# Class token's values as rows behind the last scores, and products of zeros in the waits of the front, in a vision-transformer layer

**Profiler page.** How to read it: one execution, slowest core, us unless ns; L and a number is a source line. 1 busy time by engine, 2 the same in 40 slices (tenths; PEclk the granted TensorE clock), 3 DMA queues, 4 the chain that set the end, 5 groups by cost and what they waited for, 6 DMA issues and landing times.

```text
span 121.4 us, 2189 instructions; the slowest of 8 cores (118.2 to 121.4 us)
## 1 busy us (share of the span) xinstructions
PE 104.9 (86%) x731; PEld 82.0 (68%) x731; DVE 91.4 (75%) x262; ACT 63.4 (52%) x178; POOL 35.8 (30%) x89
## 2 busy tenths in 40 slices
PE   6935969679999999997949899987998999979590
PEld 6924749547888787884414896786987898734360
DVE  0036958876056999899978769899999689889971
ACT  4009300073227788768759489594596273153840
POOL 3003522500060000023300045778758423112300
PEclk9998599555799999999999999999999999999998
DMA  4898998999940145454455300000000000000011
GB/s 122 195 285 258 323 315 283 328 255 283 348 192 0 13 161 162 136 150 151 140 191 171 114 5 0 3 0 3 5 0 0 0 8 0 0 0 0 0 46 46
DMA packets 6093, 14.25 MB, mean 117 GB/s; under 512 B 705, under 2 KB 2370, under 8 KB 5442
## 3 DMA queue, kind: packets, MB, share of 16 engines
q1 hardware_dynamic: 5810, 13.85, 37.0%
q10 hardware_dynamic: 272, 0.26, 0.7%
HBM read 9.65 MB, written 0.26 MB: 82 GB/s over the span
## 4 chain that ended last, share of the span: by engine, by line
PE 56%; DVE 17%; DMA 9%; ACT 6%; issue 4%; POOL 4%; SPq 1%; DVEq 0%; ACTq 0%; POOLq 0%
PE big L609 8%; PE big L535 8%; PE small L535 7%; PE big L560 6%; DMA staged<-in_mask_t 5%; DMA pg<-pst 4%; PE small L714 3%; PE big L667 2%; PE big L489 2%; PE small L667 2%; PE big L494 2%; PE small L695 2%; DVE mx L1226 2%; DVE pst L1209 2%; PE big L767 2%
## 5 line engine op out<-in xcount | busy, mean ns | idle before, releaser
L609 PE MATMUL big<-w_mix,pg 128*128 128x128 f32 x128 | 15.9, 279 | 1.7 <-DVE an L1317 1.1
L609 PEld LDWEIGHTS big<-w_mix,pg 128*128 128x128 f32 x128 | 14.9, 192 | 3.4 <-DVE an L1317 1.7
L882 ACT ACTIVATE pst<-big,nb 128x256 f32<-128x256 f32 x32 | 14.6, 468 | 0.0
L913 ACT ACTIVATE sqb<-big 128x512 f32<-128x512 f32 x16 | 9.4, 590 | 6.3 <-PE big L609 6.2
L1262 DVE TENSOR_REDUCE var<-sqb 128x32 f32<-128x512 f32 x16 | 10.5, 680 | 1.9 <-ACT sqb L913 1.7
L1226 DVE TENSOR_REDUCE mx<-big 128x4 f32<-128x1024 f32 x8 | 9.8, 1223 | 2.3 <-PE big L560 2.1
L1317 DVE TENSOR_TENSOR an<-big,rstd 128x512 f32<-128x512 f32 x16 | 10.4, 684 | 0.8 <-POOL rstd L1566 0.8
L535 PE MATMUL big<-xnt,w_qk 128*128 128x257 f32 x32 | 9.8, 456 | 0.7 <-ACT xnt L855 0.5
L560 PE MATMUL big<-qk_flat 64*128 64x256 f32 x64 | 9.1, 401 | 0.7 <-ACT pst L882 0.7
L1504 POOL TENSOR_TENSOR k_diag<-qk_flat,mix_in 128x2 f32<-128x2 f32 x8 | 1.6, 204 | 26.4 <-ACT qk_flat L861 26.4
L535 PE MATMUL small<-xnt,w_qk 128*128 128x257 f32 x32 | 9.1, 433 | 0.0
(11 more groups left out here) (253 smaller groups left out, 238.6 us busy)
## 6 DMA issues: line engine op xcount, KB each, us to landing
pg<-pst SPq DMA_DIRECT2D x12, 256.0 KB
w_qk<-in_w_qk SPq DMA_DIRECT2D x2, 1024.0 KB, 13.1
w_v<-in_w_v SPq DMA_DIRECT2D x1, 1024.0 KB, 10.2
staged<-in_gate_t SPq DMA_DIRECT2D x1, 1024.0 KB, 15.7
staged<-in_up_t SPq DMA_DIRECT2D x1, 1024.0 KB, 8.0
staged<-in_down_t SPq DMA_DIRECT2D x1, 1024.0 KB, 14.6
w_out<-in_w_out SPq DMA_DIRECT2D x1, 1024.0 KB, 16.4
pg<-pst SPq DMA_DIRECT2D x6, 128.0 KB
```

The lines of the kernel that those rows point to most:

```text
L609: last = mm(mix_place(n)[:, i * P:(i + 1) * P], pg[:, quarter * GB + i, j], w_mix[:], start=True, stop=True)
L882: last = A(pst_h[:, h % (2 * SLOTS), it * T:(it + 1) * T], big[p % 2][:, (j * TT + it) * T:(j * TT + it + 1) * T], ACT.Exp, bias=nb[:, h, ...
L913: A(sqb[:, n % DEPTH, :], mix_place(n)[:, :], ACT.Square, scale=0.5).then_inc(*act_mix.one(("sq", n)))
```

**Starting point.**

- median of 3 runs: 124.76 us (123.19 to 131.09)
- the profiled execution's own time: 123.58 us
- span of its slowest core: 121.4 us (all cores: 118.2 to 121.4)
- mean granted TensorE clock of the cores: 0.941 to 0.971
- busy, share of the span: PE 86%, DVE 75%, ACT 52%, POOL 30%
- TensorE between 7.2 and 10.5 us: idle, next product released by ACT kv L834
- TensorE from the end of `num` to `h`: idle from about 16.0 to 17.0 us
- `h` done; second transposes start: 18.94 us; 24.76 us
- L816: 8 bfloat16 products of 512 columns: 1.9 us busy
- L587: 16 records, 32 columns of weights each, 257 columns: 1.07 us

**Reference program.**

```
# x: (8, 64, 256, 4), one image per core; token mixing (a windowed attention-free transformer), float32
q, k, v = proj(Wq), proj(Wk), proj(Wv)                # (256 tokens, 256)
ew = exp(w_bias * local_mask); ek = exp(k)
num = einsum('ts,nsd->ntd', ew, ek * v)
den = einsum('ts,nsd->ntd', ew, ek)
y = sigmoid(q) * num / den
h = layernorm(y @ out_w + out_b + flatten(x)) * ln_g + ln_b

h = concat([cls_tok, h])                              # 257 tokens
q, k, v = split(layernorm(h) @ w_qkv)                 # 16 heads of 64
attn = softmax(q k^T * 64**-0.5)
attn = einsum('bhij,hg->bgij', attn, reattn_w)        # heads mixed
attn = (attn - mean over heads) * rsqrt(var over heads + 1e-3) * ln_gamma + ln_beta
h = h + (attn v) @ w_out + b_out

# feed-forward with 8-bit activations and ternary weights
h = h + bitlinear(silu(bitlinear(ln(h), w_gate)) * bitlinear(ln(h), w_up), w_down)
```

**Change tried.** Seven float32 products of ones at the start become seven bfloat16 products of 512 columns, on a buffer that VectorE sets to zero first. Such products are also put behind the first projections (5), behind `num` (6), behind `h` (20) and behind each of the two pairs of transposes (1 each). The one-column products for the class token's values leave the front. Instead, behind the last scores, eight products write them as 32 rows for each of four groups of columns; VectorE copies these to SBUF ahead of `quantise(0)`; behind mixing step 2 TensorE turns the wanted row of each group back into columns; and VectorE runs `class_value` in mixing step 0 of its own loop. Mixing step 3 waits for the copy, since it uses the same bank.

```diff
@@ -36,6 +36,7 @@
 AW = T + 2
 CQ, ONE = P, P + 1
 WARM = 7
+WARM_KEYS, WARM_GATE, WARM_NORM, WARM_TURN = 5, 6, 20, 1
 KEEP = 8
 SCRATCH = 1024
 POOL_PAIRS = (5, 6)
@@ -48,6 +49,9 @@
 TWO = 2
 SCALED_AT = (10, 12, 13)
 CLASS_VAR = 2
+CLASS_V = 2
+VROW_MIX = 3
+CLASS_VB = 0
 CLASS_ACT = {1: ["cx", "cln", "cex"], 2: ["qln", "qex"]}
 CLASS_POOL = {1: ["qx", "cyy"], 2: ["cw", "qyy", "qw"], 4: ["cb"]}
 CLASS_DVE = {6: ["qn3", "cn3"], 7: ["qa", "ca"]}
@@ -252,6 +256,7 @@
 
         outt = xn[:].rearrange("p t m -> p (t m)")[:, 0:MC * (P + 1)].rearrange("p (c l) -> p c l", c=MC)
         h3 = sb("h3", [P, TT + 1, M])
+        v_rows = h3[:, 0, :]
 
 
         w_sum = sb("w_sum", [P, 3])
@@ -287,7 +292,8 @@
         pckt_ps = bank6[:, 0:T]
         bank4, bank5 = big[2][:, 0:512], big[2][:, 512:1024]
         xnt_ps = [b[:, 0:MC * P].rearrange("p (c l) -> p c l", c=MC) for b in (bank4, bank5)]
-        vc_ps = big[0][:, 0:HP]
+        vrow_ps = big[1][:, 512:512 + M]
+        vc_ps = bank6[:, 400:400 + HP]
         z_ps = bank7[:, 0:M]
         total_ps = [projected[TOTAL_AT % 2][:, 392:392 + 2], bank6[:, 384:385]]
         values_ps = {(0, 0): bank6, (0, 1): bank7, (1, 0): bank4, (1, 1): bank7}
@@ -333,7 +339,7 @@
         row, first, second = TT, 0, 1
         pe_mixer = stage("pe_mixer", [("kv", 0), ("kv", 1), "q", ("den", 0), ("den", 1), "num", ("h", 0), ("h", 1), ("xt", 0), ("xt", 1)])
         act_mixer = stage("act_mixer", ["ew", ("ek", 0), ("ek", 1), "tanh", "ln", "x", ("xnt", 0), ("xnt", 1)])
-        dve_setup = stage("dve_setup", ["ones", "neg", "eps", "round", "pos", "ve0", "hbq", "wb", "cst", "cag", "cve", "xc"])
+        dve_setup = stage("dve_setup", ["zeros", "ones", "neg", "eps", "round", "pos", "ve0", "hbq", "wb", "cst", "cag", "cve", "xc"])
         pool_bias = stage("pool_bias", ["h2", "cls"])
         pool_setup = stage("pool_setup", ["qd", "vbt", "pck", "wm"])
         dve_mixer = stage("dve_mixer", [("kv", 0), ("kv", 1), ("ekv", 0), ("ekv", 1)]
@@ -343,8 +349,8 @@
                           + [("n2", tt) for tt in tiles])
         pool_mixer = stage("pool_mixer", ["sig", "res", "sx", "crs"] + [("rs", tt) for tt in tiles] + [("rs2", tt) for tt in tiles])
 
-        pe_cls = stage("pe_cls", ["v", "z"])
-        dve_cls = stage("dve_cls", ["vg", "vb", "vbt"])
+        pe_cls = stage("pe_cls", ["rows", "v", "z"])
+        dve_cls = stage("dve_cls", ["rows", "vg", "vb", "vbt"])
         act_cls = stage("act_cls", ["z"])
         pe_quant = stage("pe_quant", [("total", k) for k in range(2)])
         act_quant = stage("act_quant", [("abs", 0), ("abs", 2)])
@@ -467,10 +473,12 @@
             mm = nc.tensor.matmul
 
 
-            pe.wait_ge(*dve_setup.at("ones"))
-            for _ in range(WARM):
-                mm(big[1][:, 0:P], ones[:], ones[:], start=True, stop=True)
-
+            pe.wait_ge(*dve_setup.at("zeros"))
+            def warm(times, to):
+                for _ in range(times):
+                    mm(to[:, 0:512], w_up[:, 0, 0:P], w_up[:, 0, 0:512], start=True, stop=True)
+
+            warm(WARM, big[1])
 
             pe.wait_ge(s_in, 16)
             for st in tiles:
@@ -482,6 +490,7 @@
                 last = mm(bank6[:, c * T:(c + 1) * T], w_q_tok, xt[:, c, :], start=True, stop=True)
             last.then_inc(*pe_mixer.one("q"))
 
+            warm(WARM_KEYS, big[1])
             pe.wait_ge(*act_mixer.at("ew"))
             pe.wait_ge(*act_mixer.at(("ek", 1)))
             for c in range(MC):
@@ -494,6 +503,7 @@
                     last = mm(num_ps[c], kv[:, st, c, 1, :], ew_t[:, st, :], start=(st == 0), stop=(st == TT - 1))
             last.then_inc(*pe_mixer.one("num"))
 
+            warm(WARM_GATE, big[0])
             pe.wait_ge(s_mix, 16)
             pe.wait_ge(*dve_mixer.at(("y", MC - 1)))
             for tt in tiles:
@@ -502,13 +512,7 @@
                               start=(c == 0), stop=(c == MC - 1))
                 last.then_inc(*pe_mixer.one(("h", tt)))
 
-            pe.wait_ge(s_wv, 16)
-            pe.wait_ge(*dve_setup.at("xc"))
-            for p in pairs:
-                for c in range(MC):
-                    last = mm(vc_ps[:, p:p + 1], w_v[:, c, p * P:(p + 1) * P], xnt[:, c, T:TK],
-                              start=(c == 0), stop=(c == MC - 1))
-            last.then_inc(*pe_cls.one("v"))
+            warm(WARM_NORM, big[0])
 
             def turn_tokens(tt):
 
@@ -519,6 +523,7 @@
 
             for tt in tiles:
                 turn_tokens(tt)
+                warm(WARM_TURN, big[0])
 
 
             def qk(p):
@@ -551,8 +556,6 @@
                 last.then_inc(*pe_score.one(("sck", p)))
                 if p >= 2:
                     pe.wait_ge(*act_score.at(("e", p - 2, 1)))
-                elif p == 0:
-                    pe.wait_ge(*dve_cls.at("vb"))
                 for it in tiles:
                     for j in range(2):
 
@@ -571,6 +574,8 @@
 
 
             def values(tt, hf):
+                if (tt, hf) == (0, 0):
+                    pe.wait_ge(s_wv, 16)
                 if (tt, hf) == (1, 1):
 
                     pe.wait_ge(*act_mix.at("cln"))
@@ -601,6 +606,8 @@
                     pe.wait_ge(*dve_wmix.at("mix"))
                 else:
 
+                    if n == VROW_MIX:
+                        pe.wait_ge(*dve_cls.at("rows"))
                     pe.wait_ge(*(act_score.at(("e", HP - 1, 1)) if n < 4 else act_v.at((1, 0)) if n == 4 else act_score.at("eq")))
                 if n == NMIX // TT:
                     pe.wait_ge(s_last[1], 16 * 4)
@@ -610,6 +617,24 @@
                               start=True, stop=True)
                 last.then_inc(*pe_mix.one(("m", n)))
 
+            def class_value_rows():
+
+                pe.wait_ge(*act_score.at(("e", HP - 1, 1)))
+                for c in range(MC):
+                    for g in range(CLS_GROUPS):
+                        last = mm(vrow_ps[class_rows(g), :], xnt[:, c, TK - CLS_ROWS:TK], w_v[:, c, g * M:(g + 1) * M],
+                                  start=(c == 0), stop=(c == MC - 1))
+                last.then_inc(*pe_cls.one("rows"))
+
+            def class_value_columns():
+
+                pe.wait_ge(*dve_cls.at("rows"))
+                pe.wait_ge(*act_class_mix.at("cs"))
+                for a in range(2):
+                    last = mm(vc_ps[:, a:HP:2], v_rows[:, a * P:(a + 1) * P], ident[:, CLS_ROWS - 1:P:CLS_ROWS],
+                              start=True, stop=True)
+                last.then_inc(*pe_cls.one("v"))
+
             def turn_class_key():
 
                 pe.wait_ge(*dve_score.at(("pck", HP - 1, 1)))
@@ -645,11 +670,14 @@
                               start=(p < CLS_GROUPS), stop=(p >= HP - CLS_GROUPS))
                 last.then_inc(*pe_cls.one("z"))
 
+            class_value_rows()
             turn_class_key()
             values(1, 0)
             mix_class()
             for n in mixes[:NMIX - 2]:
                 mix_heads(n)
+                if n == CLASS_V:
+                    class_value_columns()
                 if n == CLASS_VAR:
                     class_variance()
                     total_of_down()
@@ -1026,6 +1054,7 @@
             V = nc.vector
 
 
+            V.memset(w_up[:, 0, 0:512], 0.0).then_inc(*dve_setup.one("zeros"))
             V.memset(ones[:], 1.0).then_inc(*dve_setup.one("ones"))
             V.memset(neg_half[:], -0.5).then_inc(*dve_setup.one("neg"))
             V.memset(eps_re[:], EPS_RE).then_inc(*dve_setup.one("eps"))
@@ -1139,7 +1168,6 @@
                 dve.wait_ge(*pool_mixer.at(("rs2", tt)))
                 V.tensor_scalar(xn[:, tt, :], h2[:, tt, :], mv_a[:, tt, 0:1], rs_a[:, tt:tt + 1], ALU.subtract, ALU.mult)\
                     .then_inc(*dve_mixer.one(("n2", tt)))
-            class_value()
 
             def absolute_sum():
 
@@ -1251,6 +1279,8 @@
             dve.wait_ge(*dve_score.at("pckt"))
             dve.wait_ge(*dve_score.at("pq"))
             V.tensor_copy(pckt[:, CQ:CQ + 1], pq[:, T:TK]).then_inc(*dve_score.one("pcc"))
+            dve.wait_ge(*pe_cls.at("rows"))
+            V.tensor_copy(v_rows, vrow_ps).then_inc(*dve_cls.one("rows"))
             quantise(0)
 
 
@@ -1308,6 +1338,8 @@
                     variance(n + TWO + 1)
                 if n == 0:
                     ffn_scales(1)
+                if n == CLASS_VB:
+                    class_value()
                 for step in CLASS_DVE.get(n, []):
                     class_part(step)
                 if n in SCALED_AT:
```

**After the run.** New time over old: 1.0575, so slower.

The kernel became slower: 130.58 us (median) against 124.15 us, a ratio of 1.0575 (95% interval 1.0532 to 1.0619). Ratios here leave out executions in which one half of the chip (cores 0 to 3, cores 4 to 7) ran over 1% longer than the other; of the changed kernel three remain, with all their cores at the granted clock 0.81. The clock that TensorE is granted decides the time. (A core is counted when its mean clock over the span is under 0.92, its pair when one of the two is.)

What follows compares the result with a forecast made beforehand. Where the change acts, TensorE's clock, not its work, was taken as the bound. About 4.1 us off the front, less 0.5 us charged, gave 3.6 off 123.58: 120.0, stated as 120.2 us, between 118.2 and 122.5.

Steps and rivals of the forecast that it cites:

- the whole rest moves ahead: Behind the front: weights land before needed, the scores are a TensorE chain, so everything later starts earlier; about 4.1 us off.
- two outcomes, held or fallen to half: TensorE's clock in the front: fillers hold it, sums about 3.9 us; or it falls, kernel near 128 us.
- its slower side: Six and twenty fillers at half rate outlast waits by about 1.5 and 3.6 us; near 128 us; chance of slower 0.05.
- the 4.1 us that the front was to give: Front: savings counted as 1.0 us in the sums, 2.8 in two projections, some 0.3 in the transposes.
- The sums: Two sums over the window, lines 489 and 494: fall to about 3.9 us together; 1.0 of 1.5 us counted.
- the first two projections: Line 535: 3.80 and 2.89 us fall to 1.93 each at full clock, saving 2.8 us.
- the 120.2 that was predicted: Whole kernel: 120.0 us by the sum, raised to 120.2 since one core may still lose its clock.
- nothing else holds the front: Front: no other wait limits it, as weights land before they are needed; about 4.1 us come off.
- charged 0.5 us: Class token's value rows, one more VectorE copy and three small class operations in the mixing: 0.5 us added.
- a wait of TensorE of 1.76 us: Class token's value rows: eight products, about 1.1 us, fit into this TensorE wait.

**Why the prediction was wrong.**

**The main cause.** The granted clock of TensorE fell to 0.81 (1.95 GHz) on nearly all cores and stayed there until the end, which cost some 10 us on each of them, and the products of zeros behind `h` and the transposes are what brought the fall. With them the projections of queries and keys begin at a clock of 1.00 on all eight cores, at 23.9 to 25.2 us of each core's span; 5 to 6 us later, at 29.5 to 30.5 us, the clock falls. 20 of 24 pairs of neighbouring cores in the six executions fell, against 6 of 104 in the 26 executions of the kernel before that ran beside the experiments. In one execution of the changed kernel the two halves of the chip show the price side by side: cores 0 to 3 kept 1.00 and took 117.4 to 118.2 us, cores 4 to 7 had a mean of 0.86 and took 127.5 to 128.7 us. Taking out only the fillers behind `h` and the transposes, so that the projections run at half clock until 28 to 32 us, left 0 of 40 pairs at 0.81 and 123.17 us. Keeping these and taking out only those behind the first projections and `num` left 11 of 20 pairs at 0.81, and four of five executions at 130.89 to 132.81 us; these two kernels ran on the same chip. Two of the 20 pairs of the changed kernel have mean clocks of 0.81 to 0.83, too low for a fall at 30 us alone: they fell earlier or dipped to half as well; which of the two, no trace here shows.

**The step that failed.** The prediction took it that the clock, once held by the fillers, stays at 1.00 behind the front ("the whole rest moves ahead"). It knew two outcomes, held or fallen to half, and had its slower side from fillers that run at half clock and outlast the waits. On the traced core they did not: the 20 products behind `h` ended at 21.8 us, ahead of the transposes at 22.4. The third outcome, a fall of the whole remainder to 0.81, was in no term. Its cost of 10 us a core is more than twice the 4.1 us that the front was to give, and the slowest of the 8 cores sets the time, so one pair that falls is enough.

**What the fillers brought.** The prediction put 4.1 us on the front. The sums (2.85 and 2.55 us) fell to 1.97 and 1.89 us, the first two projections (3.80 and 2.89 us) to 2.0 and 1.9 us, and the output product `h` began at 15.5 us instead of 17.0. Up to the start of the third pair's projection the gain is 34.08 - 30.52 = 3.56 us, between the slowest core before and the slowest after. Cores of the changed kernel that kept 1.00 took 117.0 to 118.8 us, where those of the kernel before took 118.2 to 121.4. Were all cores such, the time would have been some 119.6 to 120.6 us (the slowest such core of each execution took 117.8 to 118.8 us, and time and span of the profiled execution differ by 1.8 us): an estimate, near the 120.2 that was predicted. So the sizes of the gain were about right, and the missing term decided.

**A smaller miss.** The prediction said that nothing else holds the front. On one core of the traced execution something did: the scores' VectorE work stands behind a sum over `up_t`, a weight of the feed-forward, and that transfer took 10.5 us from issue to landing, so that TensorE waits 1.1 us ahead of the third projection. On the other seven cores it took 7.8 to 9.4 us and TensorE did not wait; in the kernel before it took 7.6 to 10.0 us. That the change made it longer is not shown.

**The class token's part** was charged 0.5 us. The change without any filler measured a ratio of 1.0039 (0.9987 to 1.0091), 0.5 us with about as much uncertainty, so the charge fits and is not confirmed. The eight products for the value rows were to fit into a wait of TensorE of 1.76 us; without the fillers they did, with 0.88 us of it left, while at 0.81 that wait was gone and their 1.19 us stood in the chain.

**What is shown of the mechanism and what stays open.** It is not the fillers' activity: with 60 more of them ahead of the projections, TensorE was busy with zeros past 30 us, and the clock kept 1.00 in three of four executions (two pairs of the fourth were at 0.81, by an estimate from their mean clocks not at that place). It is not saturated transfers beside full-clock products alone: with 3 MB more of transfers in the kernel before, all eight cores of the traced execution kept 1.00 through nine such microseconds, and no pair of 16 was at 0.81. A start at the full clock makes the fall frequent, but it is neither enough (without transfers beside it no pair fell behind it, by the same estimate) nor a condition: kernels whose projections begin at half clock fell too, on 6 of 104 and 2 of 40 pairs. With 4 MB more of transfers put beside such a start, 5 of 16 pairs fell about 6 us behind it, in two executions of four. That the transfers take part is argued from this and not proven, since the kernels with and without them ran on different chips; and in one execution with fillers behind `h` alone, the projections of all eight cores began at 1.00 beside filled DMA engines and nothing fell. Why 5 of 16 pairs fell there, 11 of 20 with those fillers alone and 20 of 24 in the change stays open; the change itself was not run again beside the other kernels.

The Trainium skill, page "TensorE: Matmul & The Clock Gate", section "Seeing it yourself", describes a limiter of peak current that takes a whole die to 13/16 of the clock, 1.95 GHz, once a third core of it runs dense products, and holds it while the load lasts; it adds that operands of zeros do not trip it. The trace agrees on the level (0.81 from 30 us to the end) and on the zeros (1.00 through 13 us of them in the kernel with 60 more). It differs on the die: in one execution of the changed kernel cores 4 and 5 had a mean of 1.00 and 0.99, and cores 6 and 7 of the same die 0.86. It differs on how often the clock falls, too: in 98 of 104 pairs of the kernel before, with the same dense products on all eight cores, no fall to 0.81 shows in the mean clocks. That current is what is limited, no run here can show.

**What to carry to other kernels.**

Before you fill waits to hold TensorE's clock in a kernel for all eight cores, price the full clock's own risk: here 3.6 us gained in the front brought a granted clock of 0.81 for the last 98 us, 10 us a core. Read the granted clock of every core over several executions, not only in the stretch that is filled, and count how often a core is at 0.81. Fill the waits one by one: with the fillers at the start and the sums alone no pair of 40 was at 0.81 and the ratio was 0.997 (0.9937 to 1.0002), no gain clear of the noise; those ahead of the long dense stretch were the ones that cost.

**What the runs showed of the hardware that was not expected.**

- A third level of the granted clock, 0.81, between 0.50 and 1.00, that in the traced execution of the changed kernel comes between 29.5 and 30.5 us of each core's span and then stays for the rest of the kernel.
- Cores fall in pairs (0 and 1, 2 and 3, and so on): in every execution with some cores at 0.81 and some not, both cores of a pair were on the same side.
- A slower start can be the faster kernel: without the fillers behind `h` and the transposes, projections that ran at half clock for their first 6 us on the slowest core were followed by 85 us at 1.00, and the kernel took 123.17 us instead of 130.58.
